# Where the partial sums are zeroed and the node features are loaded in a four-layer graph network

**Trace summary.** How to read it: one execution, slowest core, us unless ns; L and a number is a source line. 1 busy time by engine, 2 the same in 40 slices (tenths; PEclk the granted TensorE clock), 3 DMA queues, 4 the chain that set the end, 5 groups by cost and what they waited for, 6 DMA issues and landing times. The chain is left out here.

```text
span 4175.4 us, 58974 instructions
## 1 busy us (share of the span) xinstructions
PE 2675.7 (64%) x11768; PEld 1748.0 (42%) x11769; DVE 2913.3 (70%) x8785; ACT 538.9 (13%) x1337; POOL 2433.3 (58%) x2215
## 2 busy tenths in 40 slices
PE   0455655548546567335565656888888768777773
PEld 0344444437423333323333333444445644444441
DVE  4555555533447678645565847999998679999997
ACT  0122222211100000100000020000001222222220
POOL 1588888860577774257777517766760065555541
PEclk9877777769768888567777777999999779999996
DMA  4899999974455665045555318777880045545451
GB/s 146 209 174 175 172 174 173 174 137 123 141 174 182 185 183 119 27 150 176 183 182 179 83 66 262 251 242 251 250 229 21 29 141 150 150 141 150 140 126 43
DMA packets 342698, 653.61 MB, mean 157 GB/s; under 512 B 67767, under 2 KB 189475, under 8 KB 341410
## 3 DMA queue, kind: packets, MB, share of 16 engines
q0 software_dynamic: 153600, 335.68, 35.3%
q1 hardware_dynamic: 188866, 315.31, 23.7%
HBM read 519.60 MB, written 132.35 MB: 156 GB/s over the span
## 5 line engine op out<-in xcount | busy, mean ns | idle before, releaser
L1484 DVE TENSOR_TENSOR acc<-acc,psum 128x264 f32 (+2 forms) x1664 | 804.6, 484 | 40.5 <-PE psum L1390 29.1
L733 POOL DMA_INDIRECT sums<-acc,index x416 | 648.2, 1558 | 190.4 <-issue 110.4
L1262 POOL DMA_INDIRECT gat_e_got<-table,src_u x416 | 399.6, 961 | 283.7 <-PE psum L1390 186.6
L1390 PE MATMUL psum<-gat_got,gat_hot 128*128 128x512 f32 (+1 forms) x1664 | 523.2, 440 | 58.4 <-DVE gat_got L1462 46.9
L1262 POOL DMA_INDIRECT gat_got<-table,src_u x416 | 434.0, 1043 | 188.3 <-issue 110.0
L1262 POOL DMA_INDIRECT gat_b_got<-table,src_u x416 | 411.1, 988 | 225.3 <-POOLq L967 98.8
L1262 POOL DMA_INDIRECT gat_a_got<-table,src_u x416 | 411.1, 988 | 134.2 <-issue 90.8
L1390 PE MATMUL psum<-gat_b_got,gat_b_hot 128*128 128x258 f32 x832 | 306.4, 479 | 205.6 <-DVE gat_b_got L1462 198.1
L1390 PE MATMUL psum<-gat_a_got,gat_a_hot 128*128 128x264 f32 x832 | 312.9, 487 | 188.1 <-DVE gat_a_got L1462 183.2
L794 PE MATMUL psum<-equal,hot_w 128*128 128x128 f32 x832 | 187.2, 395 | 365.3 <-DVE hot_w L757 365.3
L1390 PEld LDWEIGHTS psum<-gat_got,gat_hot 128*128 128x128 f32 x1664 | 287.1, 194 | 301.8 <-issue 219.5
(11 more groups left out here) (467 smaller groups left out, 4841.8 us busy)
## 6 DMA issues: line engine op xcount, KB each, us to landing
ids_rows<-src_ids SPq DMA_DIRECT2D x104, 256.0 KB
hot_tab<-ones_d SPq DMA_DIRECT2D x104, 256.0 KB
gat_a_hot<-hot_tab SPq DMA_DIRECT2D x52, 512.0 KB
gat_b_hot<-hot_tab SPq DMA_DIRECT2D x52, 512.0 KB
gat_hot<-hot_tab SPq DMA_DIRECT2D x52, 512.0 KB
gat_e_hot<-hot_tab SPq DMA_DIRECT2D x52, 512.0 KB
sums<-zero SPq DMA_DIRECT2D x8, 1664.0 KB
dst_r<-dst_rows SPq DMA_DIRECT2D x104, 128.0 KB
```

The lines of the kernel that those rows point to most:

```text
L733: pool.indirect_dma_start(sums[j], bass.IndirectOffsetOnAxis(ap=index[:, s, j:j + 1], axis=0), val[:, s, j * D:(j + 1) * D], None, compute ...
L1262: pool.indirect_dma_start(got[:, tile % RING, :], None, table[C], bass.IndirectOffsetOnAxis(ap=src_u[:, tile:tile + 1], axis=0),).then_inc ...
L1390: ins = PE.matmul(sums_of(s)[:, cut], hot_of(tile), got[:, tile % RING, cut], start=True, stop=True)
L1484: V.tensor_tensor(sums, sums, sums_of(tile % SLOTS)[:, 0:R], ALU.add).then_inc(ran.sem, 1)
```

**Starting point.**

| what | us |
|---|---|
| median of the timed runs | 4163.65 |
| the profiled execution: its own time, its span | 4177.18, 4175.4 |
| busy: DVE, PE, POOL, ACT | 2913.3, 2675.7, 2433.3, 538.9 |
| order stage: DVE's first instruction (it waited for the load of `dst`) | 3.72 |
| edge stage: the load of `dst_cols` issued, last DVE instruction ends | 9.33, 78.38 |
| scatter stage: first indirect DMA, last indirect DMA start | 138.8, 921.6 |
| the 416 indirect DMAs L733 on POOL: busy, mean | 648.2, 1.558 |

**Computes.**

```
x: (3125, 256) f32; src, dst: (50000,) int32, dst sorted; edge_weight: (50000,)
x = layernorm(x + segment_sum(edge_weight[:, None] * x[dst], src) @ W0.T + b0)
x = layernorm(x + two attention layers of 4 heads and 1 head, on 625 nodes' self loops and all edges)
x = layernorm(x + attention layer of 8 heads, output projection, elu)
x = layernorm(x + attention layer of 8 heads with edge features)
```

**Patch.** The tile `zero` is now allocated outside the three stages and set by DVE at the start of the order stage, with the last block of `x`. The edge stage gets a part for ACT, which had none there: it issues the eight stores of zeros and then the two loads of `x` on its own queue and does not wait for them. Two new semaphores, `zeroed` and `x_in`, count their landing; POOL still waits for the first ahead of its first indirect DMA and PE for the second ahead of its first product, both in the scatter stage. There, SyncE now begins with the loads of `ids_rows` and `dst_r`, and POOL begins with the small constants.

```diff
--- before.py
+++ after.py
@@ -230,6 +230,8 @@
 
         passed = signal("waits_passed")
 
+        x_in = signal("x_landed")
+        zeroed = signal("sums_zeroed")
         order_rows = signal("order_rows_loaded")
         order_keyed = signal("order_keys_made")
         order_key = signal("order_keys_stored")
@@ -249,7 +251,7 @@
 
             return ap[:, bass.ds(n, 1), :].rearrange("p o d -> p (o d)")
 
-        def order_phase():
+        def order_phase(zero):
 
             (loaded, copied, chunk_in, staged, ranked) = (hload, hstore, order_in, order_staged, order_ranked)
             (keyed, counted, flagged, ones_set) = signals("order", "summed counted flagged ones_set")
@@ -343,6 +345,8 @@
                     @block.vector
                     def _(dve):
                         step = chain(dve, dve_done)
+                        V.memset(zero[:, :], 0.0)
+                        step(V.memset(x[:, NB - 1, :], 0.0))
                         dve.wait_ge(loaded.sem, loaded.at(32))
                         step(V.tensor_copy(dst_f[:, :, :], dst_i[:, :, :]))
                         step(V.tensor_tensor(falls[:, :], dst_f[:, 0, :], dst_f[:, 1, :], ALU.is_gt))
@@ -596,6 +600,15 @@
                         step(V.tensor_copy(first_pen[:, :], psum[:, 4, 0:T]))
                         dve_done.phase_ends(step.count[0])
 
+                    @block.scalar
+                    def _(act):
+                        for k in range(ACCS):
+                            for half in sums[k].rearrange("(h p r) d -> h p (r d)", h=2, p=P):
+                                act.dma_start(half, zero[:, :]).then_inc(zeroed.sem, 16)
+                        act.dma_start(x[:, 0:NB - 1, :], t["x"][0:(NB - 1) * P, :].rearrange("(n p) d -> p n d", p=P),
+                                      ).then_inc(x_in.sem, 16)
+                        act.dma_start(x[0:LAST, NB - 1, :], t["x"][(NB - 1) * P:N_NODES, :]).then_inc(x_in.sem, 16)
+
                     @block.tensor
                     def _(pe):
                         pe.wait_ge(consts.sem, consts.at(1))
@@ -646,7 +659,7 @@
 
             (hot_ready, index_ready, m_ready, m_copied, out_ready, out_copied, consts, ones_made) = signals(
                 "scatter", "hot_made index_made combined combined_copied weighed weighed_copied consts_set ones_made")
-            (rows_in, ones_out, zeroed) = (hs[:2], hs[2:4], hstore)
+            (rows_in, ones_out) = (hs[:2], hs[2:4])
             with ExitStack() as scope:
                 def tmp(name, shape, dt=F32):
                     return scope.enter_context(nc.sbuf_tensor(name, shape, dt))
@@ -665,20 +678,11 @@
                 m_sb = tmp("m_sb", [P, 2, 4 * P])
                 val = acc[:, :, :].rearrange("p n d -> p (n d)")[:, 0:16 * D].rearrange("p (s v) -> p s v", s=4)
                 dump = tmp("dump", [P, 1])
-                zero = tmp("zero", [P, (DUMP + P) // P * D // 2])
                 SD = 4 * 3
 
                 with nc.Block() as block:
                     @block.sync
                     def _(sp):
-                        sp.dma_start(x[:, 0:NB - 1, :], t["x"][0:(NB - 1) * P, :].rearrange("(n p) d -> p n d", p=P),
-                                     ).then_inc(hload.sem, 16)
-                        sp.wait_ge(consts.sem, consts.at(1))
-                        sp.dma_start(x[0:LAST, NB - 1, :], t["x"][(NB - 1) * P:N_NODES, :]).then_inc(hload.sem, 16)
-                        for k in range(ACCS):
-                            for half in sums[k].rearrange("(h p r) d -> h p (r d)", h=2, p=P):
-                                sp.dma_start(half, zero[:, :]).then_inc(zeroed.sem, 16)
-
                         def turn(i, first):
                             for s in range(4):
                                 k, h = 4 * i + s, s % 2
@@ -702,13 +706,10 @@
                         for h in range(2):
                             sp.wait_ge(rows_in[h].sem, rows_in[h].at(32 * TURNS))
                             sp.wait_ge(ones_out[h].sem, ones_out[h].at(32 * TURNS))
-                        sp.wait_ge(zeroed.sem, zeroed.at(16 * 2 * ACCS))
 
                     @block.gpsimd
                     def _(pool):
                         step = chain(pool, pool_done)
-                        step(POOL.memset(zero[:, :], 0.0))
-                        step(POOL.memset(x[:, NB - 1, :], 0.0))
                         step(POOL.memset(ones_row[:, :], 1.0))
                         step(POOL.memset(tril[:, :], 1.0))
                         whole, part = divmod(N_LOOPS, P)
@@ -782,7 +783,7 @@
 
                     @block.tensor
                     def _(pe):
-                        pe.wait_ge(hload.sem, hload.at(32))
+                        pe.wait_ge(x_in.sem, x_in.at(32))
 
                         def combine(k, h, first):
 
@@ -849,7 +850,7 @@
                         turn(TURNS // 2 - 1, False, last=True)
             for sig in (hot_ready, index_ready, m_ready, m_copied, out_ready, out_copied, ones_made):
                 sig.phase_ends(2 * TURNS)
-            for sig, n in ((hload, 32), (zeroed, 32 * ACCS), (consts, 1), (pool_done, 9), (dve_done, SD * TURNS // 2),
+            for sig, n in ((consts, 1), (pool_done, 7), (dve_done, SD * TURNS // 2),
                            *((d, 32 * TURNS) for d in ds[:4]), *((d, 32 * TURNS) for d in (*rows_in, *ones_out))):
                 sig.phase_ends(n)
 
@@ -1895,10 +1896,11 @@
         gat_8 = Layer("gat_8", 8, 2 * D, w="w3", a=("a3s", "a3d"))
         gat_e = Layer("gat_e", 8, D, edge_feats=True, w="w4", a=("a4s", "a4d"), b="b4")
 
-        order_phase()
         with ExitStack() as scope:
             src_f, dst_in, edge_w = (scope.enter_context(nc.sbuf_tensor(name, [P, TP], F32))
                                      for name in ("src_f", "dst_in", "edge_w"))
+            zero = scope.enter_context(nc.sbuf_tensor("zero", [P, (DUMP + P) // P * D // 2], F32))
+            order_phase(zero)
             edge_phase(src_f, dst_in, edge_w)
             scatter_phase(src_f, dst_in, edge_w)
         first_layer_nodes()
```

**Outcome.** Change in run time: -0.76%.

The kernel with the change took 4137.25 us, the median of six runs (4121.74 to 4140.89), against 4165.60 for the kernel before in the same series (six runs, 4161.27 to 4167.67). The ratio is 0.9924, with a 95% interval of 0.9909 to 0.9939: 25 to 38 us less. The forecast was 4127 us, range 4117 to 4139: the median lies 1.75 us inside the upper end of the range, and the interval (4128 to 4140 us, worked out from the ratio) reaches just past it.

What follows compares the result with a forecast made beforehand. Where the change acts, transfers alone were taken to bound the kernel. 43 us gained at the scatter stage's start, less 5 in the edge stage and 0.8 for the memset, made 37 us: 4127 us, range 4117 to 4139.

Steps and rivals of the forecast that it cites:

- The main cause: Scatter stage's start: 16.7 MB of transfers taken off the path; DVE starts at about 82.4 us, not 125.3, gaining 43 us.
- The price in the edge stage: Edge stage: 39 us of full DMA engines lengthen its transfer waits by at most about 6 us; 5 us taken.
- both waits: Edge stage: DVE's waits for dst_cols, at 12.0 us, and the gathers, at 46.5; together at most about 6 us more.
- The order stage's 0.8 us for the memset: Order stage: memset moved to DVE, 2.9 us on POOL, mostly under the wait for the first load; costs 0.8 us.
- The start of the scatter stage: Scatter stage's start: DVE waits only for its first two small loads, 3.5 us, from 2.7 us for one comparable load.
- the 37 of the sum: Whole kernel: 43 - 5 - 0.8 = 37 us gained, which should reach the end whole, later stages' order being untouched.
- The strongest way to the other side: Edge stage: own transfers served behind zeros, dst_cols near 50 us, stage 38 us longer; 4164 us; within 0.2% given 0.04.

**Why the prediction was right, and where its sum was off.**

**The main cause.** The forecast said that the gain comes from taking 16.7 MB of zeros and of `x` off the scatter stage's start, where every compute engine stood still, and laying them beside DVE's work in the edge stage. That is what the runs show. DVE's wait at that start fell from 46.9 to 5.6 us, the first indirect add moved from 138.8 to 102.4 us, and the kernel went from 4165.6 to 4137.25 us. DVE counted and POOL gathered while the bytes moved. With only the memsets moved the first add stayed at 138.5 us and the kernel took 4173.51 us beside 4167.86 for the one before. With the transfers given to ScalarE's queue but issued at the old time (the zeros ahead of `x`) it took 4179.28 beside the same 4167.86. With the zeros moved early and `x` left at the old time the first add came at 111.0 us and the kernel took 4144.55: the gain follows the bytes. So neither the memset nor the second queue alone is the cause; the time at which the bytes are moved is. What a second queue would give at the old time with `x` ahead of the zeros, and what moving the transfers early on SyncE's own queue would give, was not run; for the first, about 7 us of the 36 at the first add is an estimate from the end of the transfers at 132 us.

The Trainium skill has the same on its page "Trainium Kernel Development and Optimization", section "Key Constraints": transfers issued from several engines share the 16 DMA engines, and spreading them over engines saves only issue time. This case agrees for the large transfers: on ScalarE's queue at the old time they still filled the stage's start, and the first add came at 139.7 us. For the small loads beside them the second queue did more than save issue time: DVE had them at 90.7 us and not at 125.3.

**The price in the edge stage** was put at about 5 us, at most 6, from the bytes that have to pass before both waits can end. The stage opened the scatter stage 5.8 us later (84.66 against 78.87), 2.0 us of it from the load of `dst_cols` (DVE needs it before it can start counting), 3.2 us more from the gathers and 0.6 us from the reload of the stage's own small stores (a wait of 5.29 us against 4.67). The two waits that the forecast had named thus cost 5.1 us, where it took 5. With the load of `x` left out of this stage the gathers' wait was 11.7 us again, and with all transfers behind the gathers likewise. The load of `dst_cols` took 4.6 us from issue to reader in both kernels with zeros beside it and 2.2 to 2.7 in the four without. So contention is shown to be the cause. The size came out right partly by luck: the forecast let both waits end when everything had landed, at 52.5 us. The transfers went on to about 57 us, since under `x` they moved 350 to 378 GB/s and not 429, and the gathers were done before that, at 51.6.

**The order stage's 0.8 us for the memset** cannot be found in the trace: DVE did reach its last work there 0.94 us later, but SyncE's first load of the edge stage went out at 9.35 us against 9.33. In the five kernels with this memset it went out between 9.10 and 10.79 us after the same work of DVE, a spread that hides 0.8 us and whose cause was not found.

**The start of the scatter stage** was under-priced: 3.5 us from the stage's opening to DVE's first work, measured 5.1. I had taken the time of one load until its reader (2.7 us) and added for a second one; the two loads here are broadcasts of a row to 128 partitions, and DVE waited 5.57 us. That the broadcast is what makes them longer was not tested.

**The gain is not carried whole.** It was 35.5 us at DVE's start, 36.4 us at the first add and 33.9 us at the end of the scatter stage, against the 37 of the sum. The 2.5 us lost in the stage are no price of the move: from the first add to the next stage it was 791.3 us before and 792.7 to 793.9 us in all five other kernels, two of which had their transfers at the old time. The stages behind took 3236 to 3245 us in six traces of six kernels, a spread of 9 us that follows none of the changes. The median came out at 28 us of gain with an interval of 25 to 38. So 33.9 us fits the times, the 6 us between it and the median cannot be given a cause, and that the median fell inside the range, 9 us short of the sum, owes something to the width of the range.

**The strongest way to the other side** was that the edge stage's own transfers are served behind the large ones, for a time of 4164 us. In the change it did not happen, by a narrow margin that the forecast had not seen: the large transfers were done at about 57 us, and the edge stage's small stores start at 58.5. With the same transfers issued only after the gathers, at 46.4 us, they met these stores. DVE then waited 43.5 us for the data read back after them and the kernel took 4169.07 us, no better than the one before. The forecast named the loads at 12 and 46 us as the places at risk; those cost 5 us. The dangerous place was the third one, the element-wise stores and their way back through device memory at 58 to 70 us. It was safe here only because the zeros were issued at the very start of the stage.

**How the small stores came to wait.** While both queues had work, the DMA engines moved one packet of SyncE's queue for one of ScalarE's: 144 and 144 from 60 to 64 us, 142 and 141 in the next 4 us, 778 and 778 from 80 to 84, in the kernel that issued the transfers after the gathers. While the zeros were in flight, a small packet therefore waited for a row of 13 KB each time, and SyncE's queue came to some 34 packets per us, where with the change and nothing large in flight it moved 2183 in 4 us. At that pace the 1024 elements of the two element-wise stores are 30 us, an estimate that takes each element for a packet. A 2 KB store that otherwise takes 0.56 us to issue took 14.3.

The Trainium skill's page "DMA: Bandwidth & Descriptors", section "Queues, rings and completion order", says that each DMA engine goes round its queues a whole packet at a time. The trace agrees that the turn changes by packet, with the equal counts above. The page gives 9 to 17 descriptors as typical for a packet; in this trace a packet of the profile is a single row, and the turn changed after each.

**What to carry to other kernels.**

When a stage begins with large transfers and idle engines, look for an earlier stage whose engines compute on data that is already there, and price the move by the transfer waits of that stage, all of them. Bulk transfers beside row loads and gathers cost a few us here; beside element-wise stores whose result is read back they cost 38 us, since each of the many small packets waited for a large one. So give the bulk a place where it ends before such a round trip begins, and check in the trace when the DMA engines run empty. A second queue is the means to issue it without holding up small loads; by itself, at the old time and with the zeros ahead of `x`, it saved nothing.

**What was not expected of the hardware.**

- Two queues with work shared the DMA engines one packet for one, large or small: 16 and 16 packets in the half microsecond from 62.0 us, 144 and 144 in 4 us. Bytes were shared 1.70 MB to 0.04.
- The last issue of a series held ScalarE's queue for 32.06 us with the change, 32.35 us at the old time and 33.73 us behind the gathers, although it is a load of only 53 KB. That the sequencer is kept until its queue has room is the reading that fits, but no run tried the limit. In the edge stage ScalarE has nothing else to do; at the scatter stage's start its first copy could not have come before 124.6 us, whatever PE did.
- DMA engines that show a share of 1.07 moved 67 GB/s while 260 rows of `x` of 1 KB and 259 packets of a few bytes took turns (84 to 88 us, in the kernel that issued the transfers only after the gathers), and 421 to 433 GB/s at a share of 1.00 with almost only the zeros in flight (12 to 40 us, with the change). The share says that they are occupied, not that they move much. Turns alone do not explain the 67 GB/s: with the change 1367 such rows passed in 4 us by themselves (52 to 56 us, 350 GB/s), and what made each pair so slow is open.
- The whole set of transfers took 45 us before (79 to 124 us), about 47 us with the change and about 51 us on ScalarE's queue at the old time, and not the 39 us of its bytes over 429 GB/s. Before, this includes some 6 us in which POOL was still setting zeros and constants and only `x` could move. With the change the rate was about 430 GB/s under the zeros and 350 to 378 under `x`, and gathers and small loads went along.
